# Attention outputs turned by 32x32 blocks on VectorE instead of by TensorE transposes

## The chip, the cores and the metric

One core of a Trainium2 chip runs the whole program. The metric is device microseconds (us) from launch to end; the kernel before ran three times, median 541.65 us (539.89 to 542.03). The profile is of one further execution.

## The reference

The input is 32 sequences ("batches" here) of 256 tokens with 128 features. Each token is layer-normalised (xn); the result is the sum of x, an attention layer of xn and a mixture of experts of xn. Only the attention part is touched:

```python
q = q * rope + _rotate(q) * (1.0 - rope)          # 16 heads of 8 features
k = k * rope + _rotate(k) * (1.0 - rope)
att = jnp.einsum('bhtd,bhsd->bhts', q, k) * (1.0 / math.sqrt(DH))
att = jax.nn.softmax(jnp.where(causal, att, -jnp.inf), axis=-1)
y = jnp.einsum('bhts,bhsd->bhtd', att, v)
y = y.transpose(0, 2, 1, 3).reshape(b, t, d)
return y @ Wproj.T + bproj
```

The experts take, for every token, its two best of 8 experts, each expert with 64 places per group of tokens, and add gate times `gelu(x @ wi) @ wo` to the result.

## The kernel before, in words

The program has three stages. From 0 to about 112 us `norm` normalises the tokens and computes the projections; the query and key parts go to DRAM. From about 112 to 460 us `attend` computes the attention, two batches ("a pair", number n) at a time, in four steps k = 0 to 3: steps 0 and 1 are the first batch, 2 and 3 the second; within a batch the even step (s = 0) takes the first half of the heads, the odd step (s = 1) the second. From about 460 us on, `unit` computes the experts, and GpSimd adds each expert's rows to the output by 32 indirect DMAs (L1109), one after another.

Every engine has its own list of instructions, written out by hand in the order of execution, and waits on semaphores where it needs another's result. While pair n is computed, the row maxima of the scores of pair n + 1 are found: seven "max tasks" a batch, called t0 to t6 here (`max_task`, L498 to L514). TensorE fills a piece of PSUM, and VectorE reduces it (L954, called r0 to r6). The even step has t0 to t3, the odd step t4 to t6. Tasks t0, t2, t4 and t6 use banks 3 and 4, the others bank 5; so t4 can't begin before r2 has read banks 3 and 4, and t3 not before r1 has read bank 5.

In one step TensorE does, in this order: scores of two head pairs (`scores`, L533 and L537); in the even step the output projection of the previous batch (L581); a max task; the third scores; the weighted sum with the values for the step before (`weighted_sum`, L559, into bank 6); a max task; the last scores and the third chunks; a max task; in the even step one more. ScalarE takes the exponentials: L727 (banks 0 and 1), L730 (bank 2), L738 (banks 0 and 1 again). The scores of the next step overwrite banks 0 and 1, and so wait for L738.

After the second weighted sum of a batch (it comes in the next even step) bank 6 holds the unnormalised outputs, features and the sums of the weights down the partitions, tokens along the row. The way from there to the projection:

1. ScalarE copies bank 6 to `y_u` (L735), between its second and third exponential of the even step.
2. TensorE turns `y_u` by four transposes of 128x128 into bank 7 (L618), between t2 and t3 of the even step.
3. VectorE takes the reciprocals of the sums (L969) and multiplies (L972) into `y_n`; both stand behind r3.
4. In the odd step, after the third chunks and ahead of t6, TensorE turns `y_n` by two transposes into bank 7 (L608).
5. ScalarE copies to `y_t` (L743), and in the next even step TensorE projects (L581); VectorE adds the residual (L947, behind r0).

During pairs 0 and 1, VectorE also does the routing of the tokens to the experts (`route`, L883 to L931), a few instructions between the max tasks. At pair 2 TensorE and ScalarE finish it (`queues`, L487), which waits for VectorE's result.

At the end `slots_transposed(0, 0, 0)` (L622) turns the first expert's rows, `slots_kept` (L753) copies them on ScalarE, and `first_products` (L523) multiplies them. These three stand behind the turning of the last batch on TensorE and ScalarE.

Of the kernel before, what the change touches and what calls it, by code (L numbers as in the profile page):

```python
# [22 lines left out]
G = 4  # L23
# [122 lines left out]
def attend_and_mix(nc, a, at):  # L146
    ctx = ExitStack()
    with ctx:
        def sb(name, shape, dt=F32):
            return ctx.enter_context(nc.sbuf_tensor(name, shape, dt))  # L150
# [56 lines left out]
        y_u = sb("y_u", [P, 2, T])  # L207
        y_r = sb("y_r", [P, 2 * HP, 2])
        y_n = sb("y_n", [P, 2, D])
# [37 lines left out]
        yu_done = sem("yu_done"); ytr_ps = sem("ytr_ps"); yr_done = sem("yr_done"); yn_done = sem("yn_done")  # L247
        yt_ps = sem("yt_ps"); yt_done = sem("yt_done"); out_ps = sem("out_ps"); res_done = sem("res_done")
# [65 lines left out]
        def head_rows(pair, b_, first):  # L314

            return qk_dram[pair, b_, first:first + TERMS].rearrange("x (r h) t -> (x r) (h t)", h=H) if isinstance(pair, int) else \
                qk_dram[bass.ds(pair, 1), b_, first:first + TERMS].rearrange("a x (r h) t -> (a x r) (h t)", h=H)

# [122 lines left out]
        def _(pe):  # L441
# [45 lines left out]
            def queues():  # L487
# [4 lines left out]
                pe.wait_ge(yt_done, 3)  # L492
# [23 lines left out]
            def slots_transposed(i, u, h):  # L516
                pe.wait_ge(sl_in[u], 16 * (h + 1))
                need(pe, st_done, i - 1)
                for t in range(SPU):
                    ins = nc.tensor.transpose(bank(6 + u)[:, P * t:P * t + P], sl[u][:, t, 0:D], ident)  # L520
# [42 lines left out]
            def attend(n, u, h):  # L563
# [3 lines left out]
                for k in range(STEPS):  # L567
# [88 lines left out]
        def _(act):  # L656
# [49 lines left out]
            def attend(n, u, h):  # L706
# [4 lines left out]
                for k in range(STEPS):  # L711
# [19 lines left out]
                    if (k == 0 and behind) or (k == 2 and main):  # L731
                        done = 2 * n - 1 if k < 2 else 2 * n
                        act.wait_ge(pv_step, STEPS * n if k == 0 else STEPS * n + 2)
                        need(act, ytr_ps, done)
                        nc.scalar.copy(y_u[:].rearrange("p s t -> p (s t)"), bank(6)).then_inc(yu_done, 1)  # L735
# [3 lines left out]
                    if (k == 1 and behind) or (k == 3 and main):  # L739
                        done = 2 * n - 1 if k < 2 else 2 * n  # L740
                        act.wait_ge(yt_ps, done + 1)
                        need(act, out_ps, done)
                        nc.scalar.copy(y_t[:], bank(7)[:, 0:T]).then_inc(yt_done, 1)  # L743
# [406 lines left out]
```

## Time and profile before

The profiled execution took 542.19 us; from its first to its last instruction are 540.0 us, the span.

| | busy, us | share of the span | instructions |
|---|---|---|---|
| TensorE, matmul (PE) | 478.3 | 89% | 10598 |
| TensorE, weight load (PEld) | 362.4 | 67% | 10598 |
| VectorE (DVE) | 357.6 | 66% | 741 |
| ScalarE (ACT) | 315.7 | 58% | 528 |
| GpSimd (POOL) | 292.2 | 54% | 290 |

TensorE is the busiest over the whole. The shares are means over three stages that differ: what ends a wait has to be read within a stage. A matmul's time in the profile is that from its start until its result is written; neighbouring ones overlap, so that their cost in a row of them is the distance of their starts.

### The profile page before, as it was taken

How to read it: one execution, taken by the hardware profiler on the slowest of the kernel's cores; microseconds unless marked ns; L12 is line 12 of the kernel's file. 1: busy time of each engine (PE TensorE's matmuls, PEld its weight loads, DVE VectorE, ACT ScalarE, POOL GpSimd, SP SyncE). 2: the span in 40 equal slices, each digit the busy share in tenths (PEclk: the TensorE clock that was granted, in tenths of full speed). 3: DMA queues.
4: the chain of work that ended last, by engine and by line, in shares of the span. 5: the costliest groups of instructions: out<-in, count | busy, mean ns of one | idle time of the engine just before them, and what ended most of it. 6: DMA issues, size and time to landing. Idle time of an engine off the chain costs nothing.

```text
span 540.0 us, 25222 instructions
## 1 busy us (share of the span) xinstructions
PE 478.3 (89%) x10598; PEld 362.4 (67%) x10598; DVE 357.6 (66%) x741; ACT 315.7 (58%) x528; POOL 292.2 (54%) x290
## 2 busy tenths in 40 slices
PE   2999999768997999999999999998999998799980
PEld 2445445457885878878877787886887776477770
DVE  6997887778994777777777776776777661121220
ACT  3667777415664666666667667665766767533410
POOL 1498888910000078665665765754755600058885
PEclk9999999956996999999999999999999999999995
DMA  4277778840331213423333333233243114268743
GB/s 136 78 196 217 200 223 215 231 107 4 80 80 32 63 47 86 94 63 84 82 77 79 77 83 88 70 91 74 55 104 94 37 47 138 63 140 148 118 54 29
DMA packets 81936, 53.80 MB, mean 100 GB/s; under 512 B 12301, under 2 KB 78431, under 8 KB 80240
## 3 DMA queue, kind: packets, MB, share of 16 engines
q1 hardware_dynamic: 72848, 47.98, 33.8%
q0 software_dynamic: 8704, 4.32, 6.1%
q8 instruction: 83, 1.36, 1.1%
q14 instruction: 13, 0.11, 0.1%
q10 hardware_dynamic: 288, 0.03, 0.0%
HBM read 28.80 MB, written 29.95 MB: 109 GB/s over the span
## 4 chain that ended last, share of the span: by engine, by line
PE 74%; ACT 11%; DVE 6%; issue 5%; DMA 2%; POOL 1%; POOLq 1%; ACTq 0%; DVEq 0%
PE PS L559 15%; PE PS L508 10%; PE PS L537 8%; PE PS L533 7%; ACT shared L738 6%; PE PS L511 6%; PE PS L473 5%; PE PS L528 5%; PE PS L647 4%; PE PS L581 4%; PE PS L457 3%; ACT xd L675 3%; PE PS L618 3%; DVE mx L954 3%; PE PS L468 2%
## 5 line engine op out<-in xcount | busy, mean ns | idle before, releaser
L954 DVE TENSOR_REDUCE mx<-PS 128x4 f32<-128x1024 f32 (+3 forms) x224 | 202.0, 917 | 76.1 <-PE PS L511 75.8
L1093 POOL DMA_INDIRECT slot_rows<-xd x128 | 124.9, 975 | 41.1 <-issue 41.1
L533 PE MATMUL PS<-qt,kt 128*64 128x64 f16 x2048 | 111.6, 196 | 14.8 <-ACT shared L738 11.9
L508 PE MATMUL PS<-kt,qt 65*64 65x64 f16 (+2 forms) x1536 | 102.6, 231 | 9.3 <-DVE mx L954 9.1
L511 PE MATMUL PS<-kt,qt 128*64 128x64 f16 x2048 | 108.3, 199 | 0.2 <-issue 0.2
L533 PEld LDWEIGHTS PS<-qt,kt 128*64 128x64 f16 x2048 | 90.2, 112 | 21.0 <-issue 15.3
L537 PE MATMUL PS<-qt,kt 65*64 65x192 f16 (+2 forms) x1536 | 103.5, 224 | 0.8 <-issue 0.7
L738 ACT ACTIVATE shared<-PS 128x1024 f32<-128x1024 f32 x64 | 65.5, 1023 | 53.1 <-PE PS L537 52.7
L508 PEld LDWEIGHTS PS<-kt,qt 65*64 65x64 f16 x1536 | 76.5, 114 | 27.7 <-DVE mx L954 13.4
L1041 POOL TENSOR_TENSOR shared<-shared,b_all 128x512 f32<-128x512 f32 x16 | 20.5, 1279 | 132.4 <-DMA shared<-x 132.3
L511 PEld LDWEIGHTS PS<-kt,qt 128*64 128x64 f16 x2048 | 87.7, 114 | 3.1 <-issue 0.4
L727 ACT ACTIVATE shared<-PS 128x1024 f32<-128x1024 f32 x64 | 65.5, 1024 | 40.7 <-PE PS L533 38.6
L559 PE MATMUL PS<-shared,vp 128*32 128x256 f32 (+3 forms) x2048 | 85.6, 307 | 1.7 <-issue 1.7
L537 PEld LDWEIGHTS PS<-qt,kt 65*64 65x64 f16 x1536 | 80.9, 112 | 0.9 <-issue 0.8
L559 PEld LDWEIGHTS PS<-shared,vp 128*32 128x32 f32 x2048 | 58.5, 111 | 22.9 <-issue 3.3
L1109 POOL DMA_INDIRECT out<-x_in,meta_i x32 | 49.5, 1546 | 38.2 <-DVE x_in L1004 28.4
L1031 POOL TENSOR_TENSOR shared<-shared 128x512 f32<-128x512 f32 x32 | 42.0, 1331 | 17.1 <-DVE shared L786 16.8
L786 DVE SCALAR_TENSOR_TENSOR shared<-PS,b_qk_sb,cf_sb 128x512 f32<-128x512 f32 x64 | 45.1, 740 | 1.7 <-PE PS L473 0.6
L1034 POOL TENSOR_TENSOR parts<-shared,parts 128x512 f16<-128x512 f32 x32 | 36.5, 1162 | 11.3 <-ACT parts L686 11.3
L730 ACT ACTIVATE shared<-PS 128x512 f32<-128x512 f32 x64 | 38.0, 594 | 6.5 <-PE PS L533 3.9
L763 ACT ACTIVATE shared<-PS 128x512 f32<-128x512 f32 x32 | 19.1, 597 | 30.2 <-PE PS L528 30.2
L463 PE MATMUL PS<-xt,w_qk_sb 128*128 128x512 f32 x64 | 33.5, 643 | 1.1 <-DVE shared L786 0.9
(102 smaller groups left out, 602.2 us busy)
## 6 DMA issues: line engine op xcount, KB each, us to landing
qk_parts<-parts SPq DMA_DIRECT2D x32, 256.0 KB, 2.6
kt<-qk_parts SPq DMA_DIRECT2D x32, 192.0 KB
qt<-qk_parts SPq DMA_DIRECT2D x32, 192.0 KB
x_in<-x SPq DMA_DIRECT2D x16, 256.0 KB, 3.1
qk_parts<-parts SPq DMA_DIRECT2D x32, 128.0 KB, 2.6
shared<-x SPq DMA_DIRECT2D x16, 256.0 KB, 4.2
out<-shared SPq DMA_DIRECT2D x16, 256.0 KB, 4.4
slot_rows<-slot_fill SPq DMA_DIRECT2D x16, 132.0 KB, 3.2
```

Source lines behind the costliest of these rows:

```text
L508: nc.tensor.matmul(view[KQ * s:KQ * s + KQ, j, 0:KQ * chunk], columns(qt[v][b_], OPEN_ROWS, s, pr, chunk, chunk + 1), columns(kt[v][b_], O ...
L511: ins = nc.tensor.matmul(view[KQ * s:KQ * s + KQ, j, KQ * chunk:KQ * chunk + KQ], columns(qt[v][b_], P, s, pr, chunk, chunk + 1), columns( ...
L533: ins = nc.tensor.matmul(dst[KQ * s:KQ * s + KQ, 0:KQ], columns(kt[u][b_], P, s, pr, c, c + 1), columns(qt[u][b_], P, s, pr, c, c + 1), st ...
L537: ins = nc.tensor.matmul(dst[KQ * s:KQ * s + KQ, KQ:T - KQ * c], columns(kt[u][b_], OPEN_ROWS, s, pr, c, c + 1), columns(qt[u][b_], OPEN_R ...
L559: ins = nc.tensor.matmul(dst, vp[b_][:, c, HP // 2 * s + j, :], pe_t[q][:, off:off + T - KQ * c], start=(s == 0 and c == 0), stop=(s == 1 ...
L727: nc.scalar.activation(pe_t[q][:, 0:2 * UNIT], bank(0, 2), ACT.Exp, scale=SCALE).then_inc(p_exp, 1)
L738: nc.scalar.activation(pe_t[q][:, 3 * UNIT:5 * UNIT], bank(0, 2), ACT.Exp, scale=SCALE).then_inc(p_exp, 1)
L786: nc.vector.scalar_tensor_tensor(out=rot[u][:, j, :].rearrange("p (b t) -> p b t", b=2), in0=bank(j).rearrange("p (b t) -> p b t", b=2), s ...
L954: nc.vector.reduce_max(mx[:, b_, pairs[0]:pairs[-1] + 1, chunk], view[:, :, 0:KQ * (chunk + 1)], AX).then_inc(mx_done, 1)
L1031: nc.gpsimd.tensor_tensor(rot[u][:, 2 * s, :], rot[u][:, 2 * s, :], rot[u][:, 2 * s + 1, :], ALU.add).then_inc(sum_done, 1)
L1093: nc.gpsimd.indirect_dma_start(slot_dram, bass.IndirectOffsetOnAxis(ap=xd_i[:, t, ROW + c:ROW + c + 1], axis=0), xd[:, t, 0:ROW], None, bo ...
L1109: nc.gpsimd.indirect_dma_start(a["out"], bass.IndirectOffsetOnAxis(ap=meta_i[u][:, t:t + 1], axis=0), eo[u][:, t, :], None, bounds_check=N ...
```

## The change

The weighted sum writes bank 6 so that the tokens of both halves of the heads lie in blocks of 32 columns side by side: block 2b is tokens 32b to 32b + 31 of the first half, block 2b + 1 of the second. VectorE turns bank 6 by blocks of 32x32 straight into `y_u` (`nc.vector.transpose`, 128x512), takes reciprocals and multiplies there into `y_n`, and turns `y_n` by blocks (128x256) into `y_t`. The features come out in the reference's order, so that `w_o` and `b_v` are laid out anew on the host. The four and the two transposes of TensorE are gone, and ScalarE's two copies. On VectorE the first turn stands between L947 and r1, the reciprocal between r1 and r2, the product between r2 and r3, the second turn between r4 and r5. The first expert's rows now go through bank 3, and TensorE no longer waits for `y_t` ahead of `queues`.

```diff
@@ weighted_sum
-                        dst = bank(6)[CH * j:CH * j + CH, s * T + KQ * c:(s + 1) * T]
+                        dst = bank(6)[CH * j:CH * j + CH].rearrange("p (b s t) -> p b s t", s=2, t=CH)[:, KQ // CH * c:, s, :]
...
-                        ins = nc.tensor.matmul(dst, vp[b_][:, c, HP // 2 * s + j, :], pe_t[q][:, off:off + T - KQ * c],
+                        ins = nc.tensor.matmul(dst, vp[b_][:, c, HP // 2 * s + j, :],
+                                               pe_t[q][:, off:off + T - KQ * c].rearrange("p (b t) -> p b t", t=CH),
@@ TensorE, attend
                         pe.wait_ge(yt_done, 2 * n - 1 + b_)
+                        need(pe, res_done, 2 * n - 2 + b_)
...
-                    if (k == 1 and behind) or (k == 3 and main):
-                        done = 2 * n - 1 if k < 2 else 2 * n
-                        pe.wait_ge(yn_done, done + 1)
-                        for j in range(2):
-                            ins = nc.tensor.transpose(bank(7)[:, P * j:P * j + P], y_n[:, j, :], ident)
-                        ins.then_inc(yt_ps, 1)
...
-                    if (k == 0 and behind) or (k == 2 and main):
-                        done = 2 * n - 1 if k < 2 else 2 * n
-                        pe.wait_ge(yu_done, done + 1)
-                        need(pe, res_done, done)
-                        for s_ in range(2):
-                            for j in range(2):
-                                ins = nc.tensor.transpose(bank(7)[:, P * (2 * j + s_):P * (2 * j + s_) + P],
-                                                          y_u[:, s_, P * j:P * j + P], ident)
-                        ins.then_inc(ytr_ps, 1)
@@ slots_transposed
-                    ins = nc.tensor.transpose(bank(6 + u)[:, P * t:P * t + P], sl[u][:, t, 0:D], ident)
+                    ins = nc.tensor.transpose(slot_bank(i, u)[:, P * t:P * t + P], sl[u][:, t, 0:D], ident)
@@ ScalarE, attend
-                        nc.scalar.copy(y_u[:].rearrange("p s t -> p (s t)"), bank(6)).then_inc(yu_done, 1)
...
-                        nc.scalar.copy(y_t[:], bank(7)[:, 0:T]).then_inc(yt_done, 1)
@@ VectorE, attend
+                        if t == 1 and turned:
+                            dve.wait_ge(pv_step, 2 * batch + 2)
+                            nc.vector.transpose(y_u[:], bank(6)).then_inc(yu_done, 1)
+                        if t == 2 and turned:
+                            dve.wait_ge(yu_done, batch + 1)
+                            nc.vector.reciprocal(y_r[:], by_token[:, :, :, DH]).then_inc(yr_done, 1)
+                        if t == 3 and turned:
+                            dve.wait_ge(yr_done, batch + 1)
+                            nc.vector.tensor_tensor(y_n[:].rearrange("p (c s d) -> p c s d", s=2, d=DH), by_token[:, :, :, 0:DH],
+                                                    y_r[:, :, :, None].to_broadcast([P, 2 * HP, 2, DH]), ALU.mult).then_inc(yn_done, 1)
+                        if t == 5 and turned:
+                            dve.wait_ge(yn_done, batch + 1)
+                            need(dve, out_ps, batch)
+                            nc.vector.transpose(y_t[:], y_n[:]).then_inc(yt_done, 1)
                         if ahead:
                             chunk, pairs, view = max_tile(t)
                             dve.wait_ge(mx_ps, TASKS * ready + t + 1)
...
-                        nc.vector.reciprocal(y_r[:], v4[:, :, :, DH]).then_inc(yr_done, 1)
...
-                        nc.vector.tensor_tensor(yv, v4[:, :, :, 0:DH],
-                                                y_r[:, :, :, None].to_broadcast([P, 2 * HP, 2, DH]), ALU.mult).then_inc(yn_done, 1)
```

## Rows read from the trace of the kernel before

**Rows 1.** Groups of instructions by shape, whole span: busy us, mean ns | idle before.
```profile
L954 DVE TENSOR_REDUCE mx<-PS 128x4 f32<-128x1024 f32 x64 | 78.4, 1225 | 36.9 <-PE PS L511 36.7
...
L954 DVE TENSOR_REDUCE mx<-PS 128x4 f32<-128x512 f32 x64 | 43.9, 686 | 8.3 <-PE PS L511 8.3
...
L618 PE MATMUL PS<-cf_sb,y_u 128*128 128x128 f32 x128 | 21.0, 287 | 0.9 <-ACT y_u L735 0.7
...
L608 PE MATMUL PS<-cf_sb,y_n 128*128 128x128 f32 x64 | 14.2, 301 | 0.6 <-DVE y_n L972 0.5 <-issue 0.2
...
L969 DVE RECIPROCAL y_r<-PS 128x32 f32<-128x32 f32 x32 | 11.1, 348 | 7.2 <-PE PS L618 7.2
...
L962 DVE STREAM_TRANSPOSE mxt<-mx 128x32 f16<-128x32 f16 x32 | 6.8, 211 | 2.1
```

**Rows 2.** Waits, 180 to 440 us: us in total, times, longest.
```profile
PE PS L533 <- ACT shared L738: 9.1, 25, 0.5
...
PEld PS L508 <- DVE mx L954: 3.7, 22, 0.2
```

**Rows 3.** Timeline of TensorE in an even step: start us, us, what [idle before].
```profile
434.95 0.66 PE L618 MATMUL PS<-cf_sb,y_u 128*128 128x128 f32 x4
...
435.82 0.20 PE L533 MATMUL PS<-qt,kt 128*64 128x64 f16 x2
...
436.35 0.25 PE L508 MATMUL PS<-kt,qt 65*64 65x128 f16 x2
```

**Rows 4.** Timeline of VectorE in the same even step.
```profile
433.41 0.41 DVE L947 TENSOR_TENSOR shared<-PS,shared 128x256 f32<-128x256 f32 x1
434.11 0.69 DVE L954 TENSOR_REDUCE mx<-PS 128x4 f32<-128x512 f32 x1 [0.28 <-PE PS L511]
435.06 1.82 DVE L954 TENSOR_REDUCE mx<-PS 128x4 f32<-128x1024 f32 x2 [0.27 <-PE PS L511]
```

**Rows 5.** Timeline of VectorE in an even step of another batch.
```profile
195.01 0.41 DVE L947 TENSOR_TENSOR shared<-PS,shared 128x256 f32<-128x256 f32 x1
...
196.57 1.82 DVE L954 TENSOR_REDUCE mx<-PS 128x4 f32<-128x1024 f32 x2 [0.27 <-PE PS L511]
```

**Rows 6.** Timeline of ScalarE in the even step of rows 3.
```profile
433.76 0.58 ACT L735 COPY y_u<-PS 128x512 f32<-128x512 f32 x1 [0.65 <-PE PS L559]
434.60 1.02 ACT L738 ACTIVATE shared<-PS 128x1024 f32<-128x1024 f32 x1 [0.25 <-PE PS L537]
```

**Rows 7.** Timeline of TensorE behind the odd step that follows.
```profile
440.43 0.22 PE L533 MATMUL PS<-qt,kt 128*64 128x64 f16 x2 [0.36 <-ACT shared L738]
```

**Rows 8.** Busy us by stretch: length, PE, PEld, DVE, ACT, POOL, granted clock, DMA.
```profile
135.00:165.00 30.00, 27.89 (x856) 22.87 (x851) 29.13 (x49) 20.10 (x30) 2.75 (x2) 1.00 0.30 72
```

**Rows 9.** Timeline of VectorE among the routing.
```profile
147.34 0.42 DVE L947 TENSOR_TENSOR shared<-PS,shared 128x256 f32<-128x256 f32 x1
147.67 2.41 DVE L954 TENSOR_REDUCE mx<-PS 128x4 f32<-128x512 f32 x3
```

**Rows 10.** Chain that ended last, 456 to 478 us: start, length, what.
```profile
456.38 0.02 ACT shared L738
...
457.30 0.38 ACT y_t L743
...
458.43 1.27 PE PS L559 x32
...
463.36 3.67 PE PS L528 x8
...
468.00 0.67 PE PS L520 x4
...
468.69 0.59 ACT xt L756
```

**Rows 11.** Timeline of GpSimd, 430 to 540 us: its first and its last scatter.
```profile
476.60 1.61 POOL L1109 DMA_INDIRECT out<-x_in,meta_i  x1 [28.41 <-DVE x_in L1004]
...
534.30 1.54 POOL L1109 DMA_INDIRECT out<-x_in,meta_i  x1 [0.30 <-issue]
```

More of the change, by code:

```diff
@@ L206, in attend_and_mix @@
         vp = [sb(f"vp{i}", [P, NKQ, HP, CH]) for i in range(2)]
-        y_u = sb("y_u", [P, 2, T])
+        y_u = sb("y_u", [P, 2 * T])
         y_r = sb("y_r", [P, 2 * HP, 2])
-        y_n = sb("y_n", [P, 2, D])
+        y_n = sb("y_n", [P, T])
         y_t = sb("y_t", [P, T])
@@ L246, in attend_and_mix @@
         vp_done = [sem("vp_done0"), sem("vp_done1")]
-        yu_done = sem("yu_done"); ytr_ps = sem("ytr_ps"); yr_done = sem("yr_done"); yn_done = sem("yn_done")
-        yt_ps = sem("yt_ps"); yt_done = sem("yt_done"); out_ps = sem("out_ps"); res_done = sem("res_done")
+        yu_done = sem("yu_done"); yr_done = sem("yr_done"); yn_done = sem("yn_done")
+        yt_done = sem("yt_done"); out_ps = sem("out_ps"); res_done = sem("res_done")
         sl_in = sem2("sl_in"); wi_in = sem2("wi_in"); wo_in = sem2("wo_in"); d_meta = sem("d_meta"); idx_done = sem("idx_done")
@@ L317, in head_rows, with slot_bank @@
                 qk_dram[bass.ds(pair, 1), b_, first:first + TERMS].rearrange("a x (r h) t -> (a x r) (h t)", h=H)
+        def slot_bank(i, u):
+            return bank(3 if isinstance(i, int) and i == 0 else 6 + u)
         def eo_tile(t):
@@ L491, in queues @@
                 pe.wait_ge(res_done, 2)
-                pe.wait_ge(yt_done, 3)
                 for i in range(2):
@@ L730, in attend @@
                         nc.scalar.activation(pe_t[q][:, 2 * UNIT:3 * UNIT], bank(2), ACT.Exp, scale=SCALE).then_inc(p_exp, 1)
[L731 to L734, printed above, removed]
-                        nc.scalar.copy(y_u[:].rearrange("p s t -> p (s t)"), bank(6)).then_inc(yu_done, 1)
                     if main:
@@ L738, in attend @@
                         nc.scalar.activation(pe_t[q][:, 3 * UNIT:5 * UNIT], bank(0, 2), ACT.Exp, scale=SCALE).then_inc(p_exp, 1)
[L739 to L742, printed above, removed]
-                        nc.scalar.copy(y_t[:], bank(7)[:, 0:T]).then_inc(yt_done, 1)
                     if k == 1 and main:
@@ L755, in slots_kept @@
                 need(act, h_ps, 4 * (i - 1))
-                nc.scalar.copy(s_t[u][:], bank(6 + u)).then_inc(st_done, 1)
+                nc.scalar.copy(s_t[u][:], slot_bank(i, u)).then_inc(st_done, 1)
             def unit(i, u, h):
@@ L931, in route @@
                     nc.vector.tensor_copy(xd[:, :, D + 3], top[1]).then_inc(r_beside, 1)
+            by_token = y_u[:].rearrange("p (c r) -> p c r", r=CH)[:, :, 0:2 * (DH + 1)].rearrange("p c (s r) -> p c s r", s=2)
             def attend(n, u, h):
@@ L938, in attend @@
                     ready = 2 * (n + 1) + b_
+                    turned, batch = (behind, main)[b_], 2 * n - 1 + b_
                     if isinstance(n, int):
@@ L962, in attend @@
                         nc.vector.transpose(mxt[:, b_, :], mx16[:, b_, :]).then_inc(mt_done, 1)
-                    if (k == 0 and behind) or (k == 2 and main):
-                        done = 2 * n - 1 if k < 2 else 2 * n
-                        dve.wait_ge(ytr_ps, done + 1)
-                        need(dve, yt_ps, done)
-                        v3 = bank(7).rearrange("p (c r) -> p c r", r=CH)
-                        v4 = v3[:, :, 0:2 * (DH + 1)].rearrange("p c (s r) -> p c s r", s=2)
-                        nc.vector.reciprocal(y_r[:], v4[:, :, :, DH]).then_inc(yr_done, 1)
-                        yv = y_n[:].rearrange("p j (c s d) -> p (j c) s d", c=HP, s=2)
-                        dve.wait_ge(yr_done, done + 1)
-                        nc.vector.tensor_tensor(yv, v4[:, :, :, 0:DH],
-                                                y_r[:, :, :, None].to_broadcast([P, 2 * HP, 2, DH]), ALU.mult).then_inc(yn_done, 1)
             sweep(dve, attend, -1, 3, 13, 17)
@@ L1127 @@
     wv = wqkv[:, :, :, 2].transpose(4, 2, 1, 0, 3).reshape(D, 2, HP * DH)
-    bv = bqkv[:, :, :, 2].transpose(1, 0, 2, 3).reshape(P)
-    wo = np.asarray(inputs["L0_attn_Wproj"]).T.reshape(G, 2, 2, DH, D).transpose(1, 0, 2, 3, 4).reshape(P, D)
+    bv = bqkv[:, :, :, 2].reshape(P)
+    wo = np.asarray(inputs["L0_attn_Wproj"]).T
     w_r = np.broadcast_to(np.asarray(inputs["L0_ffn_w_router"])[:, None], (D, 2, NE))
```

## The prediction, on record before the changed kernel ran

> **What bounds the kernel now.** I read the page's busy shares first, then the waits of the attention stage, then single steps in the timelines of TensorE, VectorE and ScalarE, last the chain at the end. The shares make TensorE the bound, and the change takes six transposes a batch from it; so the question is whether they lie on the path that sets a step's length.
>
> *Even step.* The four L618 take 0.66 us on TensorE [rows 3]. Two things follow them. The next scores (435.82) wait for the third exponential, which runs from 434.60 to 435.62 [rows 3, 6]: without L618 they could start at most 0.2 us earlier. Behind these scores stands t4, which starts at 436.35, and it waits for r2: r2 starts at 435.06 and takes 1.225 us, so it ends at 436.29, 0.06 us before t4 [rows 1, 3, 4]. The wait list has this wait 22 times between 180 and 440 us [rows 2]. r2 itself starts when TensorE has filled t2, ahead of L618. So the even step's path runs from the weighted sum over t1, the last scores and t2 to r2 and t4, and L618 is beside it.
>
> *Odd step.* L608 (two transposes, 0.44 us busy a batch: 14.2 / 32) stands between the third chunks and t6 [rows 1]. The scores behind them wait for the third exponential: TensorE is idle 0.36 us there, and the same wait occurs 25 times [rows 2, 7]. Taking L608 out makes this idle time longer and nothing else.
>
> Between 135 and 165 us VectorE bounds, busy 29.13 of 30 us with the routing [rows 8]. At the end the chain runs through the last batch's turning into the experts; GpSimd, which has waited 28.41 us, starts its scatters at 476.60 when the first expert is done, and the last starts at 534.30 [rows 10, 11].
>
> **The change part by part.** The sum is made against the profiled execution, 542.19 us (span 540.0), 0.54 us above the median of the runs, 541.65.
>
> *TensorE's transposes:* 0.66 + 0.44 = 1.10 us a batch less work, 0 us gained while r2 and the exponential hold the steps, by the rows above. If this cover were gone, they would be worth 29 x 1.10 = 32 us (29 is the number of batches turned beside max tasks).
>
> *ScalarE's copies:* 0.58 and 0.38 us [rows 6, 10]. In the step shown the copy is over at 434.34 and the exponential starts at 434.60, waiting for TensorE: nothing gained [rows 6]. In a few batches the copy ran late and held t4; I count 0.1 us in all.
>
> *VectorE's turn of 128x512 (T512) and of 128x256 (T256).* No row has one in f32. A 128x32 turn of f16 takes 211 ns; the reductions give 1.053 ns an element ((1225 - 686) / 512) [rows 1]. At that rate T512 is 211 + 480 x 1.053 = 716 ns, T256 211 + 224 x 1.053 = 447 ns. An instruction that waits for nothing starts some 0.08 us before the one ahead of it ends (147.34 + 0.42 against 147.67) [rows 9], so they hold the queue for 0.64 and 0.37 us. Bounds for T512: 0.61 (it is no slower than a reduction of 128x512, which reads the same and writes less) and 1.14 (every element passes twice: 211 + 2 x 505 = 1221 ns, less 0.08). I take 0.64: in shape, type and source the reduction is the nearest row, and 0.64 lies next to it. The Trainium skill, Vector Engine (DVE) Microarchitecture Reference, section 3.8 (the reshape front-end), has the 32x32 array sustain one element per cycle and lane; by it the sum is the one below and rival B falls away, and no row here tests it in f32.
>
> *Their place in the even step.* New order on VectorE: L947, T512, r1, reciprocal, r2. T512 waits for the weighted sum, which is signalled at 433.76 where the copy started, and for L947, whose successor can start 0.33 us after it: T512 starts about 0.34 us after L947 does [rows 4, 6, 9]. Then T512 0.64, r1 0.61 (686 ns less 0.08), reciprocal 0.27 (348 less 0.08): r2 starts 0.34 + 0.64 + 0.61 + 0.27 = 1.86 us after L947. Now it starts 1.65 us after it (433.41 to 435.06), in other batches 1.56 (195.01 to 196.57) [rows 4, 5]. So r2 comes 0.21 or 0.30 us late, t4 with it, and all of the odd step behind t4; the idle 0.28 and 0.27 us ahead of r1 and r2 [rows 4] hides the rest. Going through the timeline from 185 to 440 us, 25 batches: 12 like rows 4 and 7 like rows 5, 12 x 0.21 + 7 x 0.295 = 4.6 us; two with r2 0.04 and 0.18 us later than in rows 4, together 0.2; four with r2 later still because TensorE stalled, 0. With ScalarE's 0.1 off: **+4.7 us**. The reciprocal now reads SBUF; 0.21 to 0.30 holds it.
>
> *What is behind it on VectorE.* The product is beside the path: r3 is late by about as much as t4. T256 stands between r4 and r5, and t5 is full only after the next weighted sum; 0.37 us fits into that wait. TensorE's projection needs `y_t` half a batch later. In pair 15 there are no max tasks, and VectorE's additions lie beside the exponentials: 0.
>
> *Routing, batches 0 to 2.* Here VectorE's queue is full: 3 x (0.64 + 0.37) = 3.0 us more. Its idle 0.87 us there [rows 8] can take most of it back, I say 0.8: **+2.2 us** (1.5 to 3.0).
>
> *The end.* TensorE projected batch 30 only after `y_t` was copied, 457.30 to 457.68, behind the last exponential (from 456.38, 1.02 us long by rows 6, so to 457.40), and the last weighted sum stood behind that at 458.43. Now `y_t` is ready early, the projection runs under the exponential, and the weighted sum starts at about 457.5 and ends at 458.8. The first expert's turn (0.67) and copy (0.59), as in the second expert's rows, no longer stand behind the last batch: products at 458.8 + 0.67 + 0.59 + 0.11 = 460.17 instead of 463.36 [rows 10]. The last batch's turn on VectorE (0.72 + 0.35 + 0.42 + 0.45 = 1.9 us) lies beside these products, 3.67 us. GpSimd's scatters start as much earlier: **-3.2 us** (-2.5 to -3.3).
>
> Sum: +4.7 + 2.2 - 3.2 = +3.7 us; 542.19 + 3.7 = 545.9 for an execution like the profiled one, 541.65 + 3.7 = **545.3 us** for the median, 0.7% slower. With T512 at 0.61 to 0.70 and the reciprocal at 0.21 to 0.30 the loop costs 3.0 to 6.5, and the whole stands at 542.9 to 548.5.
>
> **The rivals.**
>
> *A. VectorE's gaps take it all (not slower).* r2 stays where TensorE puts it if T512 holds the queue for at most 0.43 us (1.65 - 0.34 - 0.61 - 0.27). For it: 0.55 us of idle time a step. Against: 0.43 + 0.08 = 0.51 us is 1.0 ns an element with nothing left for the start, and the reductions of 512 take 0.686. Then the loop is free, routing costs 1.3, the end gives 3.2: 539.7 us.
>
> *B. Two passes in f32.* T512 1.14: 0.50 us more a batch, loop 16.5, routing 4.4, end -3.2: +17.7, 559.3 us. For it: no row shows a 4-byte turn. Against: the reductions read f32 at 1.053 ns an element.
>
> *C. The weighted sum slows.* It now writes runs of 32 columns with gaps between; no matmul in the trace writes with gaps, so no row bounds it. Twice its 1.27 us [rows 10] over 64 steps would be +81 us, 626 us; it decides from 0.06 us a step on. Against: the run in a block is unbroken for 32 f32 values. The Trainium skill, PSUM — Partial Sum Buffer, Specifications (TRN2), says that cachelines are 8 bytes and that any non-contiguous pattern slows matmuls significantly; no run here shows it.
>
> *D. TensorE bounds after all (faster).* If the waits in rows 2 were only shadows of a busy TensorE, 32 us go, and 3.2 at the end: 506 us. Against: the idle 0.36 us in rows 7.
>
> **How the numbers follow.** Chances: forecast 0.69, A 0.13, B 0.11, C 0.03, D 0.04. A measurement can tell about 0.5% (2.7 us) from no change: the bounds are 538.9 and 544.4. Faster: D and four tenths of A, 0.09. Within: the rest of A and about a third of the forecast's cases, 0.33. Slower: 0.58. Range 538 to 552: it takes in nearly all of A, and leaves out B, C, D and a little of A, 0.2. The forecast's own range is 542.9 to 548.5.
>
> **What would show it.** L618, L608, L735 and L743 gone; T512 near 0.72 and T256 near 0.45 us; r2 about 1.86 us after L947, with no idle time between, and t4 0.06 us behind its end; TensorE's idle time ahead of the odd step's successor near 0.7 us; the first L1109 about 476.6 + 6.9 - 3.2 = 480.3 us. Wrong if r2 still starts when t2 is full, if T512 is far from 0.72, or if L559's row of 32 is longer than 1.27 us.

## The result, and the profile after

The changed kernel takes 538.67 us (median), the kernel before 541.25 us in the same series: ratio 0.9954, 95% interval 0.9936 to 0.9972. It is 2.5 us faster; the forecast was 3.7 us slower, so it had the wrong sign. That 538.67 lies in the range of 538 to 552 is luck: the range reaches so low for rival A (539.7), whose mechanism did not come true, since r2 moved. The profiled execution has a span of 536.9 us (own time 538.67), against 540.0 before.

Where the 3.1 us between the two profiled executions arise is seen by cutting both at the same instructions. "Third exponential" is ScalarE's last one of a step (L738, now L723); they are counted from the first step of the first batch.

| stretch | before, us | after, us | difference | forecast |
|---|---|---|---|---|
| start to the tenth third exponential (routing in it) | 180.59 | 181.36 | +0.8 | +2.2 |
| tenth to sixtieth (25 batches beside max tasks) | 258.67 | 258.08 | -0.6 | +4.7 |
| sixtieth to the last (pair 15) | 17.12 | 17.12 | 0 | 0 |
| last to the first scatter | 20.22 | 16.92 | -3.3 | -3.2 |
| first scatter to the end | 63.4 | 63.4 | 0 | 0 |

The end came out as forecast. The loop is where the forecast failed. These are single executions: in a second profiled one of the changed kernel (h0 below, span 540.1) the five stretches are 182.64, 260.05, 17.12, 16.92 and 63.4. First the page of the kernel after, engine totals and the chain by engine and by line:

```profile
PE 451.7 (84%) x10406; PEld 341.4 (64%) x10406; DVE 380.7 (71%) x805; ACT 289.7 (54%) x464; POOL 292.2 (54%) x290
...
PE 52%; DVE 20%; issue 12%; ACT 11%; DMA 2%; POOL 1%; POOLq 1%; ACTq 0%; DVEq 0%
DVE mx L951 11%; PE PS L562 9%; ACT shared L723 6%; PE PS L511 6%; PE PS L540 5%; PE PS L477 5%; PE PS L536 5%; PE PS L531 5%; PE PS L637 4%; PE PS L514 4%; PE PS L586 4%; PE PS L461 3%; ACT xd L665 3%; PE PS L472 2%; DVE shared L930 2%
```

VectorE's reductions (L951) are now the first line of the chain. The new operations, by shape over the whole span (columns as in [rows 1]):

```profile
L951 DVE TENSOR_REDUCE mx<-PS 128x4 f32<-128x1024 f32 x64 | 76.7, 1199 | 39.3 <-PE PS L514 39.2
...
L934 DVE STREAM_TRANSPOSE y_u<-PS 128x512 f32<-128x512 f32 x32 | 22.8, 713 | 5.0 <-PE PS L562 4.9
...
L945 DVE STREAM_TRANSPOSE y_t<-y_n 128x256 f32<-128x256 f32 x32 | 13.9, 434 | 0.1
...
L937 DVE RECIPROCAL y_r<-y_u 128x32 f32<-128x32 f32 x32 | 10.7, 334 | 0.1
```

T512 takes 713 ns (forecast 716), T256 434 ns (447). From the one to the other is 1.09 ns an element; the reductions of [rows 1] take 1.053. The Trainium skill, Vector Engine (DVE) Microarchitecture Reference, section 3.8, has the 32x32 array sustain one element per cycle and lane. The trace agrees in so far as the turns in f32 keep the reductions' pace within 4% and need no second pass (T512 reads PSUM, T256 SBUF). An even step on VectorE, the kernel after, timeline (start us, us, what):

```profile
185.60 0.41 DVE L930 TENSOR_TENSOR shared<-PS,shared 128x256 f32<-128x256 f32 x1
185.95 0.72 DVE L934 STREAM_TRANSPOSE y_u<-PS 128x512 f32<-128x512 f32 x1
186.59 0.65 DVE L951 TENSOR_REDUCE mx<-PS 128x4 f32<-128x512 f32 x1
187.17 0.33 DVE L937 RECIPROCAL y_r<-y_u 128x32 f32<-128x32 f32 x1
187.42 1.16 DVE L951 TENSOR_REDUCE mx<-PS 128x4 f32<-128x1024 f32 x1
188.50 0.41 DVE L940 TENSOR_TENSOR y_n<-y_u,y_r 128x256 f32<-128x256 f32 x1
```

No line has an idle time in brackets, and r2 starts 1.82 us after the addition (forecast 1.86). But it then takes 1.16 us, not the 1.225 of [rows 1, 4]: a reduction that starts behind another instruction, instead of out of an idle queue, is about 0.07 us shorter. It ends 2.98 us after the addition; before it was 2.88 (433.41 to 436.29, [rows 4]) or 2.79 [rows 5]. So t4 is 0.10 or 0.19 us late, not 0.21 or 0.30.

The waits between 180 and 440 us, kernel after (us in total, times, longest), against [rows 2]:

```profile
PE PS L536 <- ACT shared L723: 22.0, 27, 1.0
...
PEld PS L511 <- DVE mx L951: 13.8, 47, 0.5
```

TensorE now waits for VectorE 47 times, 23 times ahead of t3 and 24 times ahead of t4. The 22 times of [rows 2] are another wait, ahead of t6, as this line of TensorE's weight loads before shows; L608 had just gone ahead of it, and r4, for which t6 waits, had ended at 438.49:

```profile
439.52 0.11 PEld L508 LDWEIGHTS PS<-kt,qt 65*64 65x64 f16 x2 [0.17 <-DVE mx L954]
```

TensorE's idle time ahead of the next scores has grown from 9.1 to 22.0 us.

### The profile page after: what moved, and what is told of

The parts are those of the page before. It is cut to its first block, busy times and chain, and to the rows that moved or that the text cites. A ratio compares the mean times of both kernels' runs of the same rounds, so it can differ in the third digit from the quotient of the medians.

```text
span 536.9 us, 24785 instructions
## 1 busy us (share of the span) xinstructions
PE 451.7 (84%) x10406; PEld 341.4 (64%) x10406; DVE 380.7 (71%) x805; ACT 289.7 (54%) x464; POOL 292.2 (54%) x290
## 4 chain that ended last, share of the span: by engine, by line
PE 52%; DVE 20%; issue 12%; ACT 11%; DMA 2%; POOL 1%; POOLq 1%; ACTq 0%; DVEq 0%
DVE mx L951 11%; PE PS L562 9%; ACT shared L723 6%; PE PS L511 6%; PE PS L540 5%; PE PS L477 5%; PE PS L536 5%; PE PS L531 5%; PE PS L637 4%; PE PS L514 4%; PE PS L586 4%; PE PS L461 3%; ACT xd L665 3%; PE PS L472 2%; DVE shared L930 2%
## 5 line engine op out<-in xcount | busy, mean ns | idle before, releaser
L951 DVE TENSOR_REDUCE mx<-PS 128x4 f32<-128x1024 f32 (+3 forms) x224 | 199.6, 905 | 55.6 <-PE PS L514 55.1
L723 ACT ACTIVATE shared<-PS 128x1024 f32<-128x1024 f32 x64 | 65.5, 1024 | 93.1 <-PE PS L540 93.1
L540 PE MATMUL PS<-qt,kt 65*64 65x192 f16 (+2 forms) x1536 | 102.2, 223 | 0.0
```

The costliest lines, as they stand in the source:

```text
L540: ins = nc.tensor.matmul(dst[KQ * s:KQ * s + KQ, KQ:T - KQ * c], columns(kt[u][b_], OPEN_ROWS, s, pr, c, c + 1), columns(qt[u][b_], OPEN_R ...
L723: nc.scalar.activation(pe_t[q][:, 3 * UNIT:5 * UNIT], bank(0, 2), ACT.Exp, scale=SCALE).then_inc(p_exp, 1)
L951: nc.vector.reduce_max(mx[:, b_, pairs[0]:pairs[-1] + 1, chunk], view[:, :, 0:KQ * (chunk + 1)], AX).then_inc(mx_done, 1)
```

## The experiments

"Loop" is the stretch from the tenth to the sixtieth third exponential in the profiled execution; a batch's "floor" is the shortest time in it from one odd step's third exponential to the next.

**e1: the reciprocal behind r2.** Changed kernel, the reciprocal one reduction later, the product too.

```diff
-                        if t == 2 and turned:
+                        if t == 3 and turned:
...
-                        if t == 3 and turned:
+                        if t == 4 and turned:
```

> The changed kernel, with the reciprocal moved from between r1 and r2 to ahead of r3, and the product from ahead of r3 to ahead of r4. Theory 1 (in the loop t4 waits for r2, which T512, r1 and the reciprocal push back; TensorE stands idle 0.1 to 0.2 us ahead of t4 in nearly every batch): r2 starts 0.25 us earlier, some 1.57 us behind L930's start instead of 1.82, the idle time ahead of t4 goes, and 25 batches give 3 to 4 us: ratio to the kernel before 0.987 to 0.990, against 0.9954 for the changed kernel. Rival (the third exponential, which ends just ahead, sets the step): at most 0.06 us a batch, 0.992 to 0.9955.

Measured: ratio 0.9911 (0.9879 to 0.9942). The floor of a batch, windows of before, after and e1, a fence each (from:to, length, then busy us of PE, PEld, DVE, ACT, POOL, granted clock, DMA share, GB/s); the first fence also has the longest batch of before, the second that of after:

```profile
364.95:377.07 12.12, 10.31 (x299) 8.34 (x300) 7.47 (x13) 6.87 (x11) 5.69 (x6) 1.00 0.34 82
...
408.62:418.71 10.09, 9.73 (x299) 8.14 (x300) 7.67 (x13) 6.88 (x10) 7.51 (x8) 1.00 0.47 116
```

```profile
201.91:212.10 10.19, 9.02 (x302) 7.52 (x296) 8.36 (x15) 6.03 (x9) 8.83 (x18) 1.00 0.42 96
...
263.67:274.76 11.09, 9.22 (x302) 7.45 (x296) 8.29 (x15) 6.02 (x8) 4.96 (x6) 1.00 0.42 102
```

```profile
207.34:217.42 10.08, 9.01 (x302) 7.51 (x296) 8.39 (x15) 6.02 (x8) 6.72 (x10) 1.00 0.42 98
```

The floor rises by 0.10 us with the change, just what r2's end is late in the first kind of step, and goes back with the reciprocal behind r2. 25 x 0.10 = 2.5 us; e1's ratio is 0.0043 below the changed kernel's, 2.3 us, between the two expectations. So r2's path does set the undisturbed batch, as forecast, at about half the forecast's price; and T512 by itself fits into what was idle. By the ratios e1 is also faster than the change itself, though the two intervals touch. (e1's profiled execution took 546.2 us, against a median of 537.52, at a mean granted clock of 0.94; only its floor is used here.) The floor stands for the first kind of step alone: the middle one of the 25 batches went from 10.09 to 10.26 us, which fits the 0.19 us by which r2 is late in the second kind.

**e2: the end put back.** Changed kernel; the first expert's turn waits for the last batch's turn again.

```diff
-                    if isinstance(n, int) and (n, k) == (PAIRS, 0):
-                        slots_transposed(0, 0, 0)
                     if isinstance(n, int) and (n, k) == (PAIRS, 1):
+                        pe.wait_ge(yt_done, 2 * PAIRS)
+                        slots_transposed(0, 0, 0)
```

> The changed kernel, but TensorE turns the first expert's rows only after the last batch's y_t is done, as the kernel before had it in effect. Theory (the changed kernel's gain at the end comes from the first expert no longer standing behind the last batch's turning): the first expert's turn starts about 2.0 us later against the last exponential, and so do the scatters and the end: ratio 0.998 to 1.000. Rival (the end is set by something else, the scatters' own pace or the loads): no change from 0.9954.

Measured: ratio 1.0010 (0.9976 to 1.0044), and 20.80 us from the last third exponential to the first scatter, 3.9 more than in the changed kernel. The chain at the end, kernel after, then GpSimd's first scatter in its timeline:

```profile
456.56 1.03 ACT shared L723
...
457.63 1.29 PE PS L562 x32
458.93 0.59 PE PS L523 x4
...
460.24 3.67 PE PS L531 x8
```

```profile
473.48 1.61 POOL L1095 DMA_INDIRECT out<-x_in,meta_i  x1 [24.96 <-DVE x_in L990]
```

The products start at 460.24; the forecast said 460.17 where [rows 10] have 463.36. In e2 the same chain:

```profile
457.86 1.34 PE PS L562 x32
...
459.22 0.73 DVE y_u L934
...
461.31 0.66 PE PS L523 x4
...
462.69 5.32 PE PS L531 x8
```

Counted from the last exponential (456.56 and 456.78) the products start 2.2 us later, near the 2.0 that I expected for the expert's turn; the rest is in the products, 5.32 us instead of 3.67, with a granted clock of 0.69 in the row of that window, where TensorE had been idle from 459.20 to 461.31:

```profile
462.69:468.01 5.32, 5.32 (x10) 2.40 (x11) 0.00 (x0) 2.99 (x4) 0.00 (x0) 0.69 0.00 0
```

So the end's gain is the early expert's, and taking it away undoes the whole gain of the change. Some 1.65 us of the 3.9 is the lower clock, which the kernel before does not have in these products.

**e3 and e4: the removals alone, in the kernel before.** In pairs 3 to 15, e3 leaves one of the four and one of the two transposes on TensorE, and e4 cuts ScalarE's copies to 32 columns; the rest of the turning is left out.

```diff
-                        for j in range(2):
+                        for j in range(2 if n < 3 or n == PAIRS else 1):
...
-                        for s_ in range(2):
-                            for j in range(2):
+                        for s_ in range(2 if n < 3 or n == PAIRS else 1):
+                            for j in range(2 if n < 3 or n == PAIRS else 1):
```

```diff
-  nc.scalar.copy(y_u[:].rearrange("p s t -> p (s t)"), bank(6)).then_inc(yu_done, 1)
+  nc.scalar.copy(y_u[:].rearrange("p s t -> p (s t)")[:, 0:wide_u], bank(6)[:, 0:wide_u]).then_inc(yu_done, 1)
...
-  nc.scalar.copy(y_t[:], bank(7)[:, 0:T]).then_inc(yt_done, 1)
+  nc.scalar.copy(y_t[:, 0:wide_t], bank(7)[:, 0:wide_t]).then_inc(yt_done, 1)
```

> The kernel before, with one of the four transposes L618 and one of the two L608 in pairs 3 to 15; the other blocks hold old data, so part of the turning is left out. TensorE has 0.44 and 0.2 us less to do in each of 26 batches, VectorE and ScalarE as much as ever. Theory 1 (both lie under r2 and under the third exponential): the usual distance of two odd steps' exponentials stays 10.09 us, and only stalls of TensorE itself can be caught up: 0 to -3 us, ratio 0.994 to 1.000. Rival (TensorE bounds the loop): -17 us, 0.969. Rival 2 (all of what the loop lost in stalls, some 3 us, comes from TensorE having no room): ratio about 0.994, with fewer stretched steps.

> The kernel before, with ScalarE's two copies cut to 32 columns from pair 3 to 15 (the rest of y_u and y_t holds old data). Theory 1: only those few batches gain in which the copy to y_u held back the third exponential: -0.2 to -2 us, ratio 0.996 to 1.000. Rival (ScalarE's relief is what made the changed kernel's loop cheaper than forecast): -3 us or more, ratio 0.9945 or below.

Measured: e3 0.9996 (0.9961 to 1.0031), e4 1.0005 (0.9973 to 1.0037). Rival D (32 us) is gone, and so is any large gain from either. What these intervals leave open is 2 us to either side, and the loop's riddle is of that size: a batch's floor is up by 0.10 us, 2.5 us in 25, and the loop as a whole is 0.6 shorter (in h0 1.4 longer).

**f1: VectorE's new work in the kernel before.** Everything of before stays; VectorE also does the new turns and a reciprocal, on a constant.

```diff
+                        if t == 1 and turned:
+                            dve.wait_ge(pv_step, 2 * batch + 2)
+                            nc.vector.transpose(z_u[:], z_s[:]).then_inc(z_done, 1)
+                        if t == 2 and turned:
+                            dve.wait_ge(z_done, batch + 2)
+                            nc.vector.reciprocal(z_r[:], z_rows[:, :, :, DH])
+                        if t == 5 and turned:
+                            nc.vector.transpose(z_t[:], z_u[:, 0:T])
```

> The kernel before, with the three instructions that the change gives VectorE ahead of r2 and between r4 and r5 (a turn of 128x512, a reciprocal, a turn of 128x256) done again on a constant, at the same places behind the same wait for the weighted sum, in all batches beside max tasks; its results are used by nobody, and TensorE, ScalarE and the end keep all that they have. So it has the loop's and the routing's cost of the change and nothing that the change takes away. The prediction's terms: +4.7 (loop) and +2.2 (routing), ratio 1.0127. By what the trace of after shows (r2 0.10 to 0.17 us late, routing 0.9): +3.4 to +5.2, ratio 1.006 to 1.010; then the change, with its loop and routing at about +0.8, must win some 3 us back in the loop from the work that it takes from TensorE and ScalarE together. If instead the loop of before has slack that hides a later r2, it is +1 at most, ratio up to 1.002, with TensorE's transposes still there.

Measured: ratio 1.0096 (1.0069 to 1.0122), +5.2 us; once more as i0 (below) 1.009 (1.0058 to 1.0121). In the two profiles the first exponential is already 0.6 and 0.8 us late, which may be the filling of the constant (h0, without it, is 0.5 us late there); without this VectorE's new work costs some 4.5 us of the 6.9 that the forecast asked for loop and routing. The changed kernel has 1 to 2 us of it left (its time, here and in h0, and its end's -3.3), so it wins some of this back.

**f2: T512 twice.** Changed kernel.

```diff
+                            if ahead:
+                                nc.vector.transpose(z_u[:], bank(6))
                             nc.vector.transpose(y_u[:], bank(6)).then_inc(yu_done, 1)
```

> The changed kernel, in which the turn of 128x512 is done twice (first into a tile that nobody reads) in the batches beside max tasks. If VectorE's queue from the residual addition to r2 sets the even step, as the prediction has it, each of the loop's 25 batches is 0.63 to 0.71 us longer: +16 to +18 us, and with the routing's batches +18 to +20, ratio 1.033 to 1.037, and TensorE's idle time ahead of t4 grows by the same. If a late r2 is taken back in the odd step (TensorE's idle 0.85 us ahead of the next scores), the odd step shortens as the even one grows and the cost is under half of it: ratio under 1.016.

Measured: ratio 1.0358 (1.0297 to 1.0420), 22 us more than the changed kernel. Windows of f2, a batch at its floor and one of the six longest ones:

```profile
228.77:239.56 10.79, 8.74 (x298) 7.35 (x292) 8.79 (x16) 6.13 (x9) 2.61 (x3) 1.00 0.37 91
...
216.30:228.77 12.47, 10.27 (x298) 8.26 (x292) 8.80 (x16) 6.13 (x8) 9.43 (x11) 0.86 0.23 58
```

The floor is 0.60 us up, nearly the whole of a second T512's hold (0.63, 199.14 to 199.77 in its timeline): nothing is hidden any more. The rest is the granted clock: 0.86 in six of the 25 batches, a mean of the two levels 1.00 (2.4 GHz) and 0.50 (1.2 GHz), each some 1.5 us longer, together 9 us. That the ratio is the expected one is therefore in part luck: the work itself made 15 of the 22 us.

**h0 to h3: the removed work put back as dummies.** h0 is the changed kernel again, h1 has six transposes of a constant on TensorE a batch, h2 two copies of a constant on ScalarE, h3 both.

```diff
+                    if ahead and ((k == 1 and behind) or (k == 3 and main)):
+                        need(pe, res_done, 2 * n - 1 + k // 2)
+                        for j in range(2):
+                            nc.tensor.transpose(bank(7)[:, P * j:P * j + P], ident, ident)
...
+                        for j in range(4):
+                            nc.tensor.transpose(bank(7)[:, P * j:P * j + P], ident, ident)
```

```diff
+                        nc.scalar.copy(z_u[:], z_s[:]).then_inc(z_kept, 1)
...
+                        nc.scalar.copy(z_u[:, 0:T], z_s[:, 0:T]).then_inc(z_kept, 1)
```

> The changed kernel once more, as the level that the other three of this call are held against: ratio 0.995 to the kernel before.

> The changed kernel with six transposes of a constant on TensorE a batch put back at the places of the six that it lost (four behind t2 in the even step, two behind the third chunks in the odd step), in the batches beside max tasks; they wait for nothing new but the residual addition, and nobody reads them. Theory: TensorE's free 1.1 us a batch is what takes back the stretched steps once VectorE's longer queue sets the even step; then this costs 3 to 4.4 us, ratio 1.001 to 1.003. Rival, ScalarE's copies: under 1 us here, ratio 0.994 to 0.997. Rival, pure loss at full price (TensorE bounds the loop now): 27 x 1.1 = 30 us, ratio 1.05.

> The changed kernel with ScalarE's two copies a batch put back (of a constant, 512 and 256 columns, at the old places, the first behind the weighted sum), read by nobody. If TensorE's free time is what takes the stretched steps back: no change, ratio 0.994 to 0.997. If it is ScalarE's relief, the copy that runs late behind the weighted sum and holds the next exponential, 3 to 4.4 us: ratio 1.001 to 1.003.

> Transposes and copies both put back, so that of the change only VectorE's work, the waits and the end are left. What f1 shows the loop and the routing to cost with all three engines loaded, less the end's 3.3 us, is +1.9 us: ratio 1.0035. If the turning's waits between the engines (copy behind weighted sum, transposes behind copy), which are not put back here, made the difference: as the changed kernel, 0.995.

Measured: h0 0.9974 (0.9947 to 1.0000), so the change's gain is rather 1.4 to 2.5 us; h1 0.9976 (0.9953 to 0.9999), h2 0.9921 (0.9908 to 0.9934), h3 0.9985 (0.9969 to 1.0002). The transposes cost 0.1 us without the copies and 3.5 us with them; the copies alone made the kernel 2.9 us faster, which neither theory had, and with the transposes there they cost 0.5 us. ScalarE's relief is therefore not where the loop's gain is from. h1 came out where its rival had it, and not at the 3 to 4.4 us of the theory that TensorE's free time takes stretched steps back. Of the transposes the four times say little: something between 0 and 3.5 us.

**i0 to i3: f1, with its old work cut.** i0 is f1 again; i1 cuts TensorE's transposes by e3's edit; i2 cuts VectorE's old reciprocal and product; i3 does both.

```diff
-                        nc.vector.reciprocal(y_r[:], v4[:, :, :, DH]).then_inc(yr_done, 1)
+                        few = 2 * HP if isinstance(n, int) and (n < 3 or n == PAIRS) else 1
+                        nc.vector.reciprocal(y_r[:, 0:few], v4[:, 0:few, :, DH]).then_inc(yr_done, 1)
```

(The product is cut to `few` in the same way.)

> f1 once more, as the level of this call: ratio 1.0096 to the kernel before.

> f1 with three of TensorE's four transposes of the even step and one of the two of the odd step left out in pairs 3 to 15, as in e3 (0.71 of 1.10 us a batch; outputs of those batches are not the reference's). If TensorE's free time takes stretched steps back once VectorE's queue holds the step, two thirds of the 2 us that h1 and h3 show for all six: 1.0 to 2.0 us less than i0. If the old reciprocal and product make f1's price: equal to i0.

> f1 with VectorE's old reciprocal and product cut to one column group in pairs 3 to 15 (0.5 us a batch less; outputs of those batches are not the reference's). If VectorE's queue behind r3 is what f1 pays for beyond h3: 2 to 3 us less than i0, ratio near 1.004. If it is the place of the transposes between the engines: equal to i0.

> Both cuts. If the two add up: 3 to 4.5 us less than i0, ratio 1.002 to 1.004, the level of the changed kernel without its gain at the end (1.0015 to 1.002). If what costs is the order of the waits between the engines itself, all of which stay: i0's ratio within 1 us.

Measured: i0 1.0090 (1.0058 to 1.0121), i1 1.0077 (1.0040 to 1.0113), i2 1.0099 (1.0067 to 1.0130), i3 1.0087 (1.0053 to 1.0121); medians 547.90, 545.91, 547.95 and 547.12 us. The old reciprocal and product cost nothing. Cutting two thirds of the transposes gives 2.0 us by i0 and i1's medians and 0.8 by i2 and i3's, 0.7 by either pair of ratios: less than the intervals can tell. The profiled executions tell more. The loop as one window, in order: before, after, i0, i1 and h3.

```profile
180.59:439.26 258.67, 246.22 (x7451) 204.84 (x7452) 192.80 (x301) 171.79 (x250) 158.19 (x179) 1.00 0.32 78
```

```profile
181.36:439.44 258.08, 226.43 (x7310) 188.57 (x7305) 209.88 (x351) 151.31 (x200) 158.38 (x179) 1.00 0.32 78
```

```profile
183.01:446.03 263.02, 248.32 (x7451) 204.92 (x7452) 217.37 (x376) 172.00 (x251) 158.51 (x179) 1.00 0.31 76
```

```profile
182.27:441.77 259.50, 241.41 (x7356) 197.94 (x7356) 216.89 (x376) 172.35 (x250) 158.50 (x179) 1.00 0.32 77
```

```profile
181.35:444.27 262.92, 247.76 (x7451) 204.92 (x7452) 209.78 (x351) 170.80 (x250) 158.90 (x179) 1.00 0.31 77
```

With the transposes on TensorE, VectorE's new work lengthens the loop from 258.67 to 263.02, 262.92 or, in h1, 260.20 us. With the transposes gone or cut it is between 258.1 and 260.1 (after, h0, e2, h2, i1, i3). The 4.3 us of i0 and h3 are near the forecast's 4.7 by luck, since the floor makes only 2.5 of them. A loop's excess over 25 floors (before: 258.67 - 25 x 10.09 = 6.4) is 6.4, 6.6, 8.5, 5.5 and 8.2 us in before, e4, i0, h1 and h3, which have all transposes, and 3.3, 5.3, 3.8, 4.0, 3.9, 5.0 and 3.8 in after, h0, e2, h2, e3, i1 and i3, which have none or a part: means 7.0 and 4.2. Each is one execution, and the groups all but meet (h0 5.3, h1 5.5). (e1, f1, f2 and i2 stay out, since the granted clock fell in some of their batches; g1 and g2 have other batches.)

Where the excess is from, in the longest batch of before, timeline of TensorE:

```profile
373.16 1.16 PE L559 MATMUL PS<-shared,vp 128*32 128x256 f32 x19
375.63 0.53 PE L559 MATMUL PS<-shared,vp 128*32 128x128 f32 x13 [1.31 <-issue]
```

TensorE stops in the middle of a weighted sum for 1.31 us, and waits for no semaphore. What stands ahead of such stops is a packet of a DMA queue that carries instructions (page of before: packets, MB, share of 16 engines):

```profile
q8 instruction: 83, 1.36, 1.1%
```

In the loop one of these packets of 16 KB starts every 4.4 us, about one for 250 matmuls and weight loads, and takes 1.1 us on average. The longest of the loop starts at 372.23 and takes 1.91 us; TensorE goes on 1.50 us after its end, at 375.63. Each of the six stops in the loop of before ends 1.35 to 1.58 us after the end of such a packet; in the loops of all runs 108 of 115 stops end 1.19 to 1.67 us after one. In 11 of the 12 stretched batches of before a hold-up of TensorE ends at such a place, some of them too short to be listed as a wait. So TensorE stands there, as far as times can tell, for its own next instructions. No run here changed how they are loaded.

What TensorE waits for in the loops of i0 and of i1:

```profile
PE PS L534 <- ACT shared L739: 9.2, 25, 0.4
PE PS L560 <- issue: 2.1, 3, 1.0
...
PE PS L534 <- issue: 1.0, 2, 0.7
PE PS L512 <- issue: 0.7, 1, 0.7
PE PS L538 <- issue: 0.2, 1, 0.2
```

```profile
PE PS L534 <- ACT shared L739: 11.3, 25, 0.5
...
PE PS L534 <- issue: 1.0, 3, 0.5
PE PS L512 <- issue: 0.9, 2, 0.6
PE PS L609 <- issue: 0.5, 1, 0.5
PE PS L538 <- issue: 0.5, 1, 0.5
PE PS L560 <- issue: 0.4, 1, 0.4
PE PS L509 <- issue: 0.2, 1, 0.2
```

The stops ("issue") sum to 4.0 us in i0 and to 3.5 in i1, the loops differ by 3.5 as well. So most of the stops are still there, but a TensorE with time to spare in a batch works them off ahead of its next wait, for VectorE or the exponential. That reading is argued from single profiled executions, not shown.

**g1 and g2: the projection in the idle time.** Changed kernel; TensorE's two projection products go from behind the even step's first scores to the end of the odd step. g2 has e1's edit as well.

```diff
-                    if s == 0 and behind:
-                        pe.wait_ge(yt_done, 2 * n - 1 + b_)
-                        need(pe, res_done, 2 * n - 2 + b_)
...
+                    if (n, k) == (2, 0):
+                        project(2)
...
+                    if s == 1 and (behind, main)[b_] and 2 * n - 1 + b_ != 2:
+                        project(2 * n - 1 + b_)
```

> The changed kernel with TensorE's two projection products (0.64 us) moved from behind the even step's first scores to the end of the odd step, where TensorE is idle for 0.85 us before the exponential ends. If the path of a batch runs over TensorE's first half of the even step, VectorE's r2 and t4, the even step is 0.64 us shorter: 25 x 0.64 = 16 us less, ratio 0.966 to the kernel before. If ScalarE's exponentials or VectorE's reductions become the bound in the even step at once, a quarter of it or less: ratio 0.988 or more.

> The same with the reciprocal and the product one reduction later, so that only the turn stands ahead of r2. It was worth 0.10 us a batch by the steps' shortest periods (10.19 to 10.09) in the changed kernel; if VectorE's path to r2 still bounds the even step, 2.5 us less than with the projection alone, ratio 0.961; if the projection's move has made another engine the bound, the two are equal.

Measured: g1 0.9680 (0.9622 to 0.9738), 526.76 us; g2 0.9622 (0.9562 to 0.9682), 524.42 us: by the ratios 14.9 and 18.0 us less than the changed kernel. A batch of g1 at its floor:

```profile
408.42:417.84 9.42, 8.90 (x302) 7.47 (x296) 8.30 (x15) 5.91 (x8) 7.42 (x8) 1.00 0.22 50
```

The floor falls by 0.77 us; that is 19 us over 25 batches, of which the loop's 247.35 us keep 11, as five batches are at the floor and the others take 9.5 to 10.9 us. Both beat the two kernels. The idle time that makes room for it is this one of the changed kernel, and for the most part the change's own doing: it was 0.36 [rows 7] when L608 stood there.

```profile
440.61 0.22 PE L536 MATMUL PS<-qt,kt 128*64 128x64 f16 x2 [0.85 <-ACT shared L723]
```

## Why the prediction was wrong

**Right.** T512 and T256 (713 and 434 ns); no idle time left from the addition to r2, and r2's start 1.82 us after it; t4 and with it the batch's floor set by r2, as f2 shows at full price and e1 by taking it back; the end, -3.3 us. Rival B (two passes) is gone by T512's row. Rival C too: the weighted sum into runs of 32 takes 1.29 us at the end against 1.27 in [rows 10], and over the whole span a matmul of it 308 ns against 307. What the Trainium skill, PSUM — Partial Sum Buffer, Specifications (TRN2), has, that any non-contiguous pattern slows matmuls significantly, does not hold for this pattern, by these rows.

**The term mis-sized.** "So r2 comes 0.21 or 0.30 us late, t4 with it." r2's start was worked out right, but the step kept r2's old duration of 1.225 us. Behind a busy queue it is 1.16, so that t4 is 0.10 to 0.19 us late. The floor shows 0.10: 2.5 us over 25 batches, and not 4.7. The same floor, 10.18 or 10.19 us, stands in every run with this order on VectorE ahead of r2 and nothing more.

**A row misread.** "The wait list has this wait 22 times": those are waits ahead of t6. That t4 hangs on r2 rested on the 0.06 us between them alone. It holds all the same: in e3, with most of L618 gone, the floor stays at 10.09 us, and f2 adds 0.60 us to it for its second T512, which holds the queue for 0.63.

**The step that failed.** "TensorE's transposes: 1.10 us a batch less work, 0 us gained while r2 and the exponential hold the steps." This holds for an undisturbed batch: cut alone, two thirds of the transposes leave its floor at 10.09. But half of the batches of before aren't undisturbed. I had seen four with TensorE stalled, and priced them at 0 as steps in which r2's delay would not show; that their stalls would cost less once TensorE had time to spare I did not ask. In the profiled loops the excess over the floors falls from 6.4 to 3.3 us (5.3 in h0), and in i0 against i1, which differ by two thirds of the transposes alone, from 8.5 to 5.0. So by the profiles 1 to 3.5 us came back, against the 2.5 of the late r2. By the times of the cuts and additions it is 0 to 3.5 us, and the most direct of them, h1 against h0, shows 0.1. That the transposes' time gives stops back is thus the reading that fits best, but it is not shown, and its size stays open; ScalarE's copies, by e4 and h2, are not the cause.

**Routing.** Forecast +2.2; the tenth exponential is 0.8 us late, in h0 2.1. A part of this is the clock. From 160 to 180 us, before, after and h0 (columns as in e1's windows):

```profile
160.00:180.00 20.00, 16.29 (x378) 12.57 (x374) 11.92 (x22) 10.34 (x16) 1.48 (x1) 0.74 0.18 44
```

```profile
160.00:180.00 20.00, 15.46 (x378) 12.10 (x382) 13.74 (x25) 9.78 (x15) 1.34 (x1) 0.83 0.21 51
```

```profile
160.00:180.00 20.00, 14.94 (x352) 11.13 (x350) 13.21 (x26) 9.24 (x14) 1.27 (x1) 0.74 0.23 57
```

The granted clock is 0.74 before and in h0, and 0.83 in after; the levels in it are 1.00 (2.4 GHz) and 0.50 (1.2 GHz). From the first exponential to the tenth are 55.48 us before, 57.01 in h0 and 56.23 in after. At the same clock the routing costs 1.5 us, the low end of the forecast's 1.5 to 3.0; the 0.8 of after comes with a higher clock. f1 and i0, which have T512 and T256 and an extra reciprocal, take 1.3 and 1.6 us more than before, at 0.83. The changed kernel moves its one reciprocal and does not add one, and no longer waits for ScalarE's copy (`yt_done`) ahead of the routing's products. I did not separate these.

Sum by the profiles: routing +0.8, floor +2.5, excess -3.1, end -3.3: -3.1 us, the difference of the spans. For h0: start +0.5, routing +1.5, floor +2.5, excess -1.1, end -3.3: +0.1 us, again the difference of the spans. So the floor and the end are the same in both, and routing and excess differ from one execution to the next by as much as the whole change. By the ratios of the two series, with 19 and 12 executions, it is 1.4 to 2.5 us faster.

## What to carry to other kernels

Work that is off the path of an undisturbed step is not worth nothing: read a loop's longest steps beside its shortest, and if an engine's steps are stretched by stops of its own, ask what time to spare on it would give back. When a wait goes and leaves idle time, look at once for what could be moved into it: here that was worth six times the change. When an instruction that used to wait gets a busy queue ahead of it, take its duration from rows that follow one another without a gap. Before a wait in a list is used as evidence, find one of its lines in the timeline.

## What the hardware showed that I had not expected

- TensorE's stops in mid-stream: before, between 0.2 and 1.3 us, six of them with 3.1 us in all by the waits of the loop, in places where no semaphore is waited for, each ending 1.35 to 1.58 us after the end of a 16 KB packet of instructions.
- The granted clock falls inside the loop, not only in the gaps: six of 25 batches of f2 show 0.86, with TensorE busy for some 8.8 of 10.9 us in the batches between and idle 1.03 us ahead of the scores at 217.47; in e2 the 2.1 us that TensorE waits at the end are followed by 5.32 us at 0.69 where 3.67 us were enough at 1.00 in after. Both 0.86 and 0.69 are means of the levels 1.00 (2.4 GHz) and 0.50 (1.2 GHz).
- The mean granted clock over twelve executions was 0.956 in h0 and 0.961 in h1. The transposes need not be the reason, as h2, without them, shows 0.960 over six. Within h0 and h1 an execution with 0.01 more clock is about 3 us shorter (a line through the twelve); by that line h1 would have taken 1.3 us more at h0's clock, an estimate.
- h2, with more work on ScalarE, was faster than h0, and the intervals do not meet. I have no explanation.
